# Token tower on one core: an opening in halves, shared transposes of the experts' last columns, row numbers kept by ScalarE, empty rows with a spare place

## The diff under test

In the opening the windows of group 0 come in two transfers and everything of group 0 up to the keys and queries is done for two tiles at a time; `WARM` (11 idle products) becomes `FILL` (2 and 6); the low parts of `wqk` are made in two pieces. The order of the routing section changes on PE, ACT and DVE, and three small operations go from DVE to ACT. In the experts, the rows of slots 0 and 1 stand so that their last 64 columns are neighbours and turn in one transpose, in `rows` and in `turn`; slot 1 is loaded by two transfers; the copies of the last columns are two each. A row's number and gate are in its first two columns. Empty rows of `sorted_x` are filled from `empty`, whose first column holds a spare place, so that `pad` falls away and `kept` and `dest` are plain copies, on ACT.

```diff
-WARM = 11
+FILL = (2, 6)
+ROW_AT = (D + 2 + P // 2, 2 * (D + 2 + P // 2), 0)
+ROWS = ROW_AT[1] + 2 + P
+KEPT = (1, 2, 0)
...
 # SP
-            sp.dma_start(cls[:, :], classes).then_inc(s_cls, 16)
-            sp.dma_start(ids[:, 0, :], windows[:, 0:GN]).then_inc(s_win0, 16)
+            for b in range(2):
+                sp.dma_start(ids[:, 0, b * S:(b + 1) * S], windows[:, b * S:(b + 1) * S]).then_inc(s_win0[b], 16)
...
-                    sp.dma_start(sorted_x.rearrange("(s p) d -> p s d", p=P),
-                                 zero[:, :].unsqueeze(1).to_broadcast([P, SLOTS, ROW])).then_inc(s_zx, 16)
+                    sp.wait_ge(s_empty, 2)
+                    for at in range(0, SLOTS, n):
+                        sp.dma_start(slots[:, at:at + k, :], empty[:, 0:k, :]).then_inc(s_zx, 16)
...
-                    sp.dma_start(xs[:, odd, j, :], sorted_x[bass.ds((i * LANES + j) * P, P), :]
+                    if j == 1:
+                        sp.dma_start(xs[:, at - D + P:at], rows[:, 2 + P:ROW])
+                        sp.dma_start(xs[:, at:at + 2 + P], rows[:, 0:2 + P])
+                    else:
+                        sp.dma_start(xs[:, at:at + ROW], rows)
...
 # ACT
             embed(0)
+            embed(1)
             act.wait_ge(s_aw[0], 16)
             act.activation(wqk[:, 0::2, :], raw_qk[:, :, :], ACT.Copy).then_inc(s_whi, 1)
+            high_first(0)
             act.activation(wvg[:, 0::2, :], raw_vg[:, :, :], ACT.Copy).then_inc(s_whi, 1)
-            embed(1)
-            high(0)
+            high_first(1)
...
+            turned_last(1)
             logits(0)
-            turned_last(1)
+            act.activation(spent[:, :], half_gb[:, :], ACT.Silu)
             high3(2)
             logits(1)
-            act.activation(spent[:, :], half_gb[:, :], ACT.Silu)
             high3_last(0)
+            high3_last(1)
             logits(2)
-            high3_last(1)
...
+            act.activation(tmp2[:, :, 1], ratio[:, :], ACT.Copy, bias=1.0).then_inc(s_exp, 1)
+            act.activation(alpha[:, 1, :], one[:, :, 0], ACT.Copy, scale=-0.5, bias=0.5).then_inc(s_exp, 1)
+            act.activation(alpha[:, 0, :], one[:, :, 0], ACT.Copy, scale=0.5, bias=0.5).then_inc(s_exp, 1)
...
-                act.activation(xst[odd][0:D1, 2, :], bank[1][0:D1, 0:LANES * P], ACT.Copy).then_inc(s_xhi, 1)
+                for j in range(2):
+                    act.activation(tail_of(xst[odd][:, 2, :], j), tails_in(bank[1], j, LANES), ACT.Copy)
...
+            def keep(i, odd):
+                act.activation(kept[:, odd, :, :], rows[:, :, 0:2], ACT.Copy).then_inc(s_kept, 1)
+            def places(i, odd, before):
+                act.wait_ge(s_kept, i + 1)
+                if before is not None:
+                    act.wait_ge(s_st[odd], 16 * LANES * before)
+                act.activation(dest[:, odd, :], kept[:, odd, :, 0], ACT.Copy).then_inc(s_dest, 1)
...
                 gate(i, 2)
+                if before:
+                    places(i - 1, 1 - odd, stored)
+                if more:
+                    keep(i + 1, 1 - odd)
                 if before:
                     second_part(i - 1, 1 - odd)
...
 # DVE, the opening
-            make_onehot(0)
-            statistics(0, 0, lambda t: emb[:, t, :], 1e-12, s_emb)
+            onehot_first(0)
+            onehot_first(1)
+            for b, tiles in enumerate((first, second)):
+                gathered(0, 0, lambda t: emb[:, t, :], s_emb, tiles)
+                variance_first(0, b, 1e-12)
...
+            scaled_by_gamma(0, first)
+            embedding_norm(0, first)
+            gathered(1, 0, h_of(0), s_h0, first)
+            variance_first(1, 0, 1e-5)
+            scaled_by_gamma(0, second)
+            embedding_norm(0, second)
+            normed(0, first)
+            gathered(1, 0, h_of(0), s_h0, second)
+            variance_first(1, 1, 1e-5)
+            weights_low(0)
+            low_first(0)
+            normed(0, second)
+            weights_low(1)
+            low_first(1)
...
 # DVE, the experts
-                dve.tensor_copy(kept[:, odd, :, :], xs[:, odd, :, D:ROW]).then_inc(s_kept, 1)
...
-            def places(i, odd):
-                dve.scalar_tensor_tensor(out=pad[:, odd, :], in0=kept[:, odd, :, 0], scalar=0.0, ...)
-                dve.tensor_tensor(dest[:, odd, :], pad[:, odd, :], kept[:, odd, :, 0], ALU.add)
...
+                parts = ((2 * P, 0, P), (HID, P, HID)) if j == 1 else ((j * HID, 0, HID),)
+                for at, a, b in parts:
+                    dve.scalar_tensor_tensor(out=hs[:, at:at + b - a], in0=bank[2 + j][:, HID + a:HID + b], ...)
...
 # PE
+            def keys_queries_first():
+                cols = slice(0, S)
+                pe.wait_ge(s_hi, 1)
+                for k, (a, w) in enumerate(((0, 0), (1, 0), (2, 2), (0, 1), (2, 3))):
+                    for m in range(4):
+                        pe.matmul(product_bank(m)[:, cols], wqk[:, w, m * P:(m + 1) * P], xt[:, a, cols],
+                                  start=k == 0, stop=k == 4)
+                    if k == 3:
+                        transposes_first(1)
+                # and the other 256 columns, block after block
...
             logits(0)
             transposes3_last(0)
-            router(2)
-            transposes3_last(1)
-            logits(1)
             pe.wait_ge(s_wog, TILES)
             shared_up(0, 0, (1,))
+            transposes3_last(1)
+            router(2)
+            logits(1)
+            router(GROUPS - 1, 0)
             logits(2)
-            router(GROUPS - 1, 0)
...
+            counts(0)
             shared_up(0, 2)
-            counts(0)
-            shared_up(0, 3, (0,))
             counts(1)
-            shared_up(0, 3, (1,))
+            shared_up(0, 3)
...
                 for j in range(LANES):
-                    mm = pe.transpose(bank[1][0:D1, j * P:(j + 1) * P], xs[:, odd, j, P:D], ident[:, :])
-                mm.then_inc(s_xT, 1)
+                pe.transpose(bank[1][:, 0:P], xs[:, at[0] + P:at[0] + 2 * P], ident[:, :])
+                pe.transpose(bank[1][0:D1, P:2 * P], xs[:, at[2] + P:at[2] + D], ident[:, :]).then_inc(s_xT, 1)
...
-                    mm = pe.transpose(bank[6][0:HID - P, j * P:(j + 1) * P], hs[:, j, P:HID], ident[:, :])
+                    if j == 1:
+                        pe.transpose(bank[6][:, 0:P], hs[:, P:2 * P], ident[:, :])
+                pe.transpose(bank[6][0:HID - P, P:2 * P], hs[:, 2 * HID + P:], ident[:, :]).then_inc(s_hT, 1)
```

More of the change, by code:

```diff
@@ L185, in tower @@
         lgT = ys[0:2 * ROUTER, :, :, :].rearrange("p a b c -> p (a b c)")[:, 0:2 * GN].rearrange("p (a n) -> p a n", a=2)
-        at_slot = xs[0:1, :, :, :].rearrange("p a b c -> p (a b c)")[:, 0:SLOTS * EXPERTS].rearrange(
+        wide = xs[:, 2 * ROWS:].rearrange("p (e t) -> p e t", t=TILES)
+        at_slot = xs[0:1, 0:SLOTS * EXPERTS].rearrange(
             "p (s e) -> p s e", e=EXPERTS)
         back = [wgu[:, k, 0:TILES * D].bitcast(F32).rearrange("p (t d) -> p t d", d=D) for k in range(2)]
-        s_win0 = sem("s_win0")
+        s_win0 = [sem(f"s_win0{b}") for b in range(2)]
         s_win = sem("s_win")
@@ L198, in tower @@
         s_idn = sem("s_idn")
+        s_wol = sem("s_wol")
+        s_qlo = sem("s_qlo")
         s_const = sem("s_const")
@@ L288, in tower, with tail_of, tails_in @@
         s_out = sem("s_out")
+        def tail_of(x, odd, high=True):
+            at = D1 * (odd if high else 1 - odd)
+            return x[at:at + D1, :].rearrange("p (t q) -> p t q", q=P)[:, odd::2, :]
+        def tails_in(b, odd, tiles):
+            return b[D1 * odd:D1 * odd + D1, 0:(tiles + 1 - odd) // 2 * P].rearrange("p (t q) -> p t q", q=P)
         def wait(eng, s, value):
@@ L483, in _ @@
             pool.memset(fresh[:, :, 0:1], 0.0).then_inc(s_const, 1)
+            pool.memset(empty[:, :, :], 0.0).then_inc(s_empty, 1)
+            rsqrt_first(1, 0)
+            rsqrt_first(1, 1)
             pool.wait_ge(s_whi, 2)
+            pool.wait_ge(s_qlo, 2)
             pool.tensor_tensor(wvg[:, 1::2, :], raw_vg, wvg[:, 0::2, :].bitcast(F32), ALU.subtract).then_inc(s_wlo, 1)
-            rsqrt(1, 0)
             rsqrt(0, 1)
+            pool.wait_ge(s_empty, 1)
+            pool.wait_ge(s_cst, 48)
+            pool.tensor_copy(empty[:, :, 0], spare).then_inc(s_empty, 1)
             for g in range(GROUPS):
@@ L514, in store @@
                     pool.indirect_dma_start(out=routed, out_offset=bass.IndirectOffsetOnAxis(
-                        ap=dest[:, odd, j:j + 1].bitcast(U32), axis=0), in_=ys[:, odd, j, :], in_offset=None,
+                        ap=dest[:, odd, KEPT[j]:KEPT[j] + 1].bitcast(U32), axis=0), in_=ys[:, odd, j, :], in_offset=None,
                         bounds_check=2 * (TILES + LANES) * P, oob_is_err=True).then_inc(s_st[odd], 16)
@@ L695, in second_part, with round_ @@
                     act.activation(ys[:, odd, j, :], down_bank(j)[:, 1, :], ACT.Copy).then_inc(s_y2, 1)
```

(146 more changed lines are left out.)

161 lines of the change are left out of this document (85 added, 76 removed).

## The program it belongs to

```python
h = concat(conv3(onehot), conv5(onehot), conv7(onehot)) * mask      # B, S, 192
h = layernorm(h) * gamma + beta
x = layernorm(h)
q, k = elu(x @ Wq) + 1, elu(x @ Wk) + 1; v = x @ Wv                 # 4 heads of 64
S_t = S_(t-1) + k_t v_t^T; z_t = z_(t-1) + k_t
h = h + ((q_t S_t) / max(q_t . z_t, 1e-6)) @ Wo * sigmoid(x @ Wg)
x = layernorm(h)
gates, idx = top_k(softmax(x @ router_w), 2); gates /= sum(gates)
routed = sum over the two of gates * (silu(x @ w_gate[e]) * (x @ w_up[e])) @ w_down[e]
shared = (silu(x @ ws_gate) * (x @ ws_up)) @ ws_down
alpha = sigmoid(x @ sg_w + sg_b)
h = h + alpha * shared + (1 - alpha) * routed
```

## Baseline

| what | before |
|---|---|
| time, median of 3 | 283.19 us |
| the profiled execution | 284.96 us |
| its span | 283.2 us |
| busy PE / PEld / DVE / ACT / POOL | 264.0 / 238.9 / 191.6 / 142.5 / 121.5 us |
| the chain that ended last, by engine | PE 71%, DVE 12%, issue 5%, POOL 5%, DMA 3%, ACT 3% |
| PE products of the experts' up part, L1506 | x195, 40.2 us |
| scatter of rows, L505 on POOL | x32, 32.8 us, mean 1024 ns |
| granted TensorE clock | 0.999 |

### One profiled run, no edit

How to read it: one execution, slowest core, us unless ns; L and a number is a source line. 1 busy time by engine, 2 the same in 40 slices (tenths; PEclk the granted TensorE clock), 3 DMA queues, 4 the chain that set the end, 5 groups by cost and what they waited for, 6 DMA issues and landing times.

```text
span 283.2 us, 5189 instructions
## 1 busy us (share of the span) xinstructions
PE 264.0 (93%) x1613; PEld 238.9 (84%) x1613; DVE 191.6 (68%) x559; ACT 142.5 (50%) x329; POOL 121.5 (43%) x138
## 2 busy tenths in 40 slices
PE   1669999999999998899999999999999999999994
PEld 1557898898898887677898998899999999998893
DVE  1899978587448698867327423166888888886285
ACT  2337859828737743636303102135667666764210
POOL 0420556346336581100577777200565555556300
PEclk9999999999999999999999999999999999999999
DMA  5609996005005006000124122332334334212396
GB/s 109 213 2 267 264 213 171 0 2 167 2 2 154 13 2 230 22 2 0 42 83 129 56 77 80 101 82 62 95 102 128 110 98 127 71 57 72 117 357 239
DMA packets 20799, 29.17 MB, mean 103 GB/s; under 512 B 3031, under 2 KB 15402, under 8 KB 20774
## 3 DMA queue, kind: packets, MB, share of 16 engines
q1 hardware_dynamic: 17256, 21.76, 27.3%
q0 software_dynamic: 3408, 7.02, 7.1%
q10 hardware_dynamic: 110, 0.08, 0.1%
HBM read 16.38 MB, written 12.46 MB: 102 GB/s over the span
## 4 chain that ended last, share of the span: by engine, by line
PE 71%; DVE 12%; issue 5%; POOL 5%; DMA 3%; ACT 3%; SPq 0%; DVEq 0%; POOLq 0%; ACTq 0%
PE bank L1506 12%; PE bank L1363 11%; PE bank L1282 7%; PE bank L1289 6%; PE bank L1238 4%; PE bank L1380 4%; POOL sorted_x L505 4%; PE bank L1222 4%; PE bank L1299 3%; PE bank L1527 3%; PE bank L1525 2%; PE bank L1236 2%; DVE h L1171 2%; PE bank L1497 2%; PE bank L1513 2%
## 5 line engine op out<-in xcount | busy, mean ns | idle before, releaser
L514 POOL DMA_INDIRECT routed<-ys,dest x39 | 37.9, 972 | 47.4 <-DVE ys L1135 39.4
L1363 PE MATMUL bank<-x3t,wgu 128*128 128x512 f32 x240 | 57.3, 394 | 0.1
L1363 PEld LDWEIGHTS bank<-x3t,wgu 128*128 128x128 f32 x240 | 44.5, 188 | 9.6 <-DVE hid L864 0.5
L505 POOL DMA_INDIRECT sorted_x<-x,pos x32 | 32.8, 1024 | 29.9 <-DVE pos L1047 19.7
L647 ACT ACTIVATE sg<-bank 128x512 f32<-128x512 f32 x24 | 14.3, 597 | 50.7 <-PE bank L1363 50.7
L864 DVE TENSOR_TENSOR hid<-bank,sg 128x512 f32<-128x512 f32 x24 | 16.5, 689 | 29.4 <-ACT sg L647 19.7
L1380 PE MATMUL bank<-wsdn,hid 128*128 128x192 f32 x192 | 32.4, 326 | 0.6 <-DVE hid L864 0.6
L1380 PEld LDWEIGHTS bank<-wsdn,hid 128*128 128x128 f32 x192 | 31.4, 190 | 1.3 <-issue 1.0
L451 POOL TENSOR_TENSOR wgu<-stage,wgu 128x768 fp32r<-128x768 f32 x12 | 22.0, 1855 | 10.0 <-DVE xt L770 9.8
L432 POOL TENSOR_TENSOR rstd<-var_eps,half_neg 128x4 f32<-128x4 f32 x11 | 11.8, 1073 | 31.4 <-DVE var_eps L741 31.3
L1506 PE MATMUL bank<-wgu,xst_even 128*128 x105 | 21.5, 347 | 0.0
(11 more groups left out here) (179 smaller groups left out, 547.8 us busy)
## 6 DMA issues: line engine op xcount, KB each, us to landing
stage<-w_gu_dram SPq DMA_DIRECT2D x12, 384.0 KB, 3.5
sorted_x<-zero SPq DMA_DIRECT2D x1, 3783.0 KB, 21.8
xs<-sorted_x SPq DMA_DIRECT2D x39, 97.0 KB, 2.0
wgu<-routed SPq DMA_DIRECT2D x8, 384.0 KB, 5.8
stage<-w_dn_dram SPq DMA_DIRECT2D x4, 384.0 KB, 4.7
out_dram<-h SPq DMA_DIRECT2D x3, 384.0 KB, 4.6
ids<-windows_dram SPq DMA_DIRECT2D x4, 198.0 KB
routed<-ys,dest POOLq DMA_INDIRECT x39
```

The lines of the kernel that those rows point to most:

```text
L505: pool.indirect_dma_start(out=sorted_x, out_offset=bass.IndirectOffsetOnAxis(ap=pos[:, k, t:t + 1].bitcast(U32), axis=0), in_=x3[:, t, :], ...
L514: pool.indirect_dma_start(out=routed, out_offset=bass.IndirectOffsetOnAxis(ap=dest[:, odd, j:j + 1].bitcast(U32), axis=0), in_=ys[:, odd, ...
L1363: mm = pe.matmul((shared_bank, up_bank)[k](g, m)[:, :], w, x, start=n == 0, stop=n == 4)
```

## A guess before measuring

TensorE was taken to bound the rounds and nearly fill routing, while the opening waited on VectorE, the embedding and GpSimd. Opening 4.5, routing 1.2 and rounds 2.5 sum to 8.2 us saved: 275.0 us, between 272.0 and 278.5.

## Measured

New time over old: 0.9889, so faster.

The changed kernel takes 280.12 us (median of 7, 279.63 to 281.77) against 283.26 us for the kernel before beside it: a ratio of 0.9889, with a 95% interval of 0.9862 to 0.9916. It is 3.1 us faster; 8.2 were forecast, and the time lies outside the forecast range of 272.0 to 278.5.

What follows compares the result with a forecast made beforehand.

Steps and rivals of the forecast that it cites:

- The opening, counted at 4.5 us: Up to group 0's keys and queries: two tiles at a time fill VectorE's waits, ending these about 5 us earlier; 4.5 counted.
- the one on the slack: Next 18.54 us: VectorE, busy 16.50 us preparing group 1, has 2 us of slack, so only part of the gain returns.
- The routing section, counted at 1.2 us: New order takes about half of TensorE's missing 3 us; only the earlier start of the scatter's last transfer counts, 1.2 us.
- The rounds, counted at 2.5 us: 13 expert rounds: two transposes of 0.11 us fall away each round, 2.9 us in all; 2.5 counted, allowing for ScalarE waits.
- The way to the other side: ScalarE delays hidden rows' copies 0.9 us in each of 13 rounds, group 1 cancels the opening's gain: 284.5 us; slower 0.04.

## Review

### Why the prediction was wrong

**The main cause of the outcome.** Most of the 3.1 us comes from the two transposes that fall away in each of the 13 expert rounds. With one transpose put back in each of the two places the kernel took 283.45 us, 3.3 us more than the changed kernel's 280.12 and no less than before (ratio 1.0020, 0.9993 to 1.0048). In the traces 2.6 of the 3.3 us stand before the last round's products; the rest stands behind them, and no run shows why. The change without its new opening gave a ratio of 0.9897, the whole change 0.9889.

**The opening, counted at 4.5 us: wrong, it was worth nothing.** The new opening alone, put into the kernel before, took 283.53 us against 282.92 us. The prediction said that halving the work brings the end of the first keys and queries 5 us forward and that VectorE has enough slack afterwards to keep 4.5 us. A part of the first is there: these products ended at 21.93 us instead of 26.2 us in the trace that was read, and instead of 24.77 us in a second trace of the same kernel, so 2.8 us are the change's. The step that failed is the one on the slack. It took 2 us of it from the whole stretch of 18.54 us from the first keys and queries to those of group 1. But each of the four values' products of group 0 waits for a feature (elu + 1 of a block of keys or queries) from VectorE, and the last feature starts 5.6 us into this stretch. Up to there VectorE has no slack: in the trace that was read it waited 0.17 us before the first feature and then not at all. VectorE of the kernel after, from the first feature to the last:

```profile
21.79 0.68 DVE L893 SCALAR_TENSOR_TENSOR kphi<-bank,xp 128x512 f32<-128x512 f32 x1
22.78 1.40 DVE L867 SCALAR_TENSOR_TENSOR emb<-emb,mv,gam 128x192 f32<-128x192 f32 x4 [0.30 <-POOL rstd L462]
24.10 0.68 DVE L893 SCALAR_TENSOR_TENSOR qphi<-bank,xp 128x512 f32<-128x512 f32 x1
24.70 1.40 DVE L873 SCALAR_TENSOR_TENSOR h<-emb,rstd,bet 128x192 f32<-128x192 f32 x4
26.02 0.68 DVE L893 SCALAR_TENSOR_TENSOR kphi<-bank,xp 128x512 f32<-128x512 f32 x1
26.62 0.61 DVE L848 BATCH_NORM_STATS2 stat<-h 128x6 f32<-128x192 f32 x2
27.15 0.67 DVE L893 SCALAR_TENSOR_TENSOR qphi<-bank,xp 128x512 f32<-128x512 f32 x1
```

The last feature starts at 27.15 us. In the second trace of the kernel before it starts at 26.23 us, so VectorE is later than before at this point, not earlier. There the scaling of group 1 by gamma, 1.41 us, ran at 20.61 us, ahead of the features and beside TensorE's keys and queries; now it stands between two features, and TensorE waits. The waits of the opening were not filled either: from 4.3 us to the last feature's end VectorE was busy 19.58 of 23.46 us in the kernel after and 19.02 of 22.54 us in the second trace of before, so it was idle for 3.9 and 3.5 us. Work in halves costs it more (two low parts of 0.42 us instead of one of 0.68). So the values' products, done in 4.1 us before, took from 22.6 to 29.15 us. Taking 1.5 us of VectorE's work on group 1 out of this stretch started group 1's keys and queries 1.4 us earlier and brought the kernel to 278.15 us; only moving it behind later features gave 0.46 us in the trace.

**The trace that was read.** The prediction also took one execution for the kernel. In that trace group 1's keys and queries start at 40.62 us; in a second one of the same kernel they start at 39.17 us, with the change but the old opening at 39.09 us, and with the whole change at 38.98 us. So of the apparent gain of 1.6 us there, 1.45 us belonged to the one execution: 0.37 us of it was there at the first one-hot, and nearly all the rest was one VectorE operation held for 1.8 us beside a GpSimd subtraction, where the second trace has one held for 0.8 us. The sign was in the profile: the profiled time was 284.96 us against a median of 283.19, and four equal operations took 3.14 us on the chain where the four before them took 1.40.

**The routing section, counted at 1.2 us: about right in its own stretch, not shown in the time.** From group 1's keys and queries to the start of the scatter's last transfer the changed kernel gained 1.0 us on the second trace of before (138.00 to 137.01 us); TensorE's idle time in the section fell by 1.2 us. The new order was not tried alone, and the kernel with the transposes put back, which has it, is no faster than the kernel before.

**The rounds, counted at 2.5 us: the mechanism right, the size 2.05 us.** A round went from 5.33 to 5.12 us, 0.21 us for the two transposes of 0.11 us. From the scatter's last transfer to the last round's products it is 2.05 us (73.26 to 71.21 us), since the first rows now come 0.4 us later after that transfer (5.98 against 5.57 us): one load is two transfers, and the issue of the second, 0.43 us, stands on the chain. ScalarE's additional work, 0.7 us a round, cost nothing that shows: with the transposes back, the rounds are as long as before (5.31 us). Together the last round's products start 3.2 us earlier than in the second trace of before: 0.2 up to group 1's keys and queries, 1.0 up to the scatter's last transfer, 2.05 from the rounds.

**The way to the other side.** The prediction's way to a longer time had ScalarE hold the hidden rows' copies back by 0.9 us in each round, and group 1's preparation give the opening's gain back. The first half did not come, as the length of a round shows; the second is what happened. Its sum was wrong as well: 13 rounds of 0.9 us are 11.7 us, and with the opening's 4.5 us they lead from 275.0 to 291.2 us, not to 284.5.

### What to carry to other kernels

Slack is to be counted up to the operation that the next stage waits for, not over the stage: here nearly all of VectorE's 2 us came after the last feature. When work is brought forward on the engine that waits, look at the total work of the engine that feeds it; halving operations adds to that total. And before durations are taken from a trace, compare the profiled execution's time with the median, and equal operations with one another.

### What the runs showed of the hardware

- A VectorE operation with two SBUF inputs took 2,229 ns instead of 408 beside a GpSimd subtraction of 2.18 us that had started first. The Trainium skill, "SBUF — State Buffer", section "Summary: rules for kernel authors", says that where VectorE has two SBUF inputs and GpSimd reads SBUF, the second of the two to issue "fully blocks until the first finishes". The trace agrees: VectorE's block ended at 14.93 us, after GpSimd's at 14.71. Where the two started within 0.03 us of each other, in the change with the old opening (12.75 and 12.77 us), the VectorE operation took its usual 412 ns and the subtraction 2.38 us instead of 2.08. The statistics beside the same subtraction in the second trace of before took their usual 0.34 us each.
- In the profiled execution of the new opening alone the granted clock fell to 0.50 and stayed there from 27 to 30 us, after three microseconds in which TensorE was busy 0.42, 0.86 and 0.51 us. The trace of the kernel after has gaps at the same place (busy 0.16 us from 24 to 25 and 0.36 us from 26 to 27) and a clock of 1.00 throughout them. Six of that kernel's seven executions had a clock of 0.998 or more, and the slowest, 281.77 us, had 0.994. With VectorE's work cut, four executions lay at 0.998 to 1.000 and within 0.3 us.
- In the chain of the rounds a transpose of 64 columns took 0.11 us of TensorE's time, as one of 128 did, which is why joining two of 64 halves their cost.
- ScalarE copied 64x384 in 473 ns; as 64x256 and 64x128 it took 367 and 272 ns, 166 ns more.
